# A graph layer on one core: the sums of edges spread evenly between the counted tiles, and one load per chunk

## The chip, the cores and the metric

The kernel runs on one core of a Trainium2 chip. The metric is the device time of one execution in microseconds (us). The engines are TensorE (PE; its weight loads are shown as PEld), VectorE (DVE), ScalarE (ACT), GpSimd (POOL) and SyncE (SP).

## The reference

There are 6250 nodes and 206,250 edges, sorted by their destination; both have 128 features in float32. Two blocks follow each other, each behind a layer norm and added to its input. The first is a graph convolution, the second sums the attributes of the edges into their destinations and runs a small network on the result:

```python
h = relu(layernorm(x))
H = batchnorm(h @ W.T + b)
dinv = rsqrt(1 + segment_sum(ones, dst))
out = segment_sum(H[src] * (dinv[src] * dinv[dst])[:, None], dst) + H * dinv[:, None] ** 2
x = x + relu(out)
h = relu(layernorm(x))
agg = segment_sum(edge_attr, dst)
y = relu(concat([h, agg, u[0] for each node]) @ W1 + b1)
x = x + relu(y @ W2 + b2) @ W3 + b3
```

## The kernel before, in words

The kernel has a head (degrees, first layer norm, linear map, batch norm; the scaled H is written to a table in HBM and kept as `table_sb` in SBUF), a main loop, and a last block (second layer norm and the network). The change is to the main loop, with small parts in head and last block.

**What the main loop sums.** The edges are cut into three blocks of 108 groups; a group is 640 edges, five tiles (`GT`) of 128. A chunk takes four groups (`CG`) of each block, so 20 tiles (`CT`) per block, and there are `S` = 27 chunks s. For all 60 tiles of a chunk the attributes are summed into their destinations. For 20 of them (block 1) the table rows of the sources are gathered from HBM and summed; for the other 40 the rows are not gathered but counted: `build(d, q)` (line 975) makes, by one matmul of two one-hot matrices, the counts of how often each table row is wanted by each destination of tile q, and `multiply` (line 990) multiplies the counts with the table. d is a dense half of a chunk (d = 2s and 2s + 1, 20 tiles each, `DN` = 54).

**The engines.** VectorE makes the one-hot matrices: `make_quad` (lines 871 and 876) `lo_hot` and `key_hot` for four tiles, two quads ahead at most; `make_hot` (line 885) `attr_hot` and `rows_hot` for the sums; `make_place` (903). TensorE builds the counts in PSUM, two tiles (a pair) at a time; ScalarE copies a pair to `counts_sb` (`save_pair`, line 821). The multiplies of half d run between the builds of half d + 1, from its fifth tile on, three after each build and four after the last one. `sum_chunk(a)` (line 1010) sums the attributes of four groups: 20 matmuls of 128 x 128 attributes with four one-hot matrices of 32 columns, which stand side by side in the array; in float32 each is two instructions, so a run has 40. `sum_rows(s, t)` (line 1024) does the same for gathered tile t, four matmuls or eight instructions. ScalarE saves the sums (`save_sums`), TensorE places them into a window of 96 nodes (`place_sums`, line 1038, and `place_product`, line 1047), VectorE adds the window to `acc` (`add`, line 926) and joins the two parts of a product (`join`, line 910).

**The order** is written out by hand on each engine, in 10 steps b per chunk, one quad each. TensorE has `sum_chunk` at the end of steps 2, 5 and 8 and `sum_rows` at 1, 3, 4, 6 and 8 (`SUM_AT`, `ROWS_AT`). Steps 0 and 5 are the first four tiles of a half, without multiplies. VectorE makes, between quad b = 0 and quad b = 1, also `rows_hot`, the first `attr_hot`, a join and a place.

**The loads.** SP loads attributes group by group, 320 KB each, into six buffers (`ATTRS`), as sums set them free (line 800). GpSimd issues the gathers, four indirect transfers per tile (line 809), into five buffers, one per tile of a chunk.

**The weights** w1, w2 and w3 of the last block are loaded in the head with all others, and `b1u` (the bias with u) is made there, by a matmul at line 523.

## Time and profile before

| | |
|---|---|
| median of 3 runs | 1002.13 us (1002.13 to 1002.94) |
| the profiled execution | 1001.47 us, span 999.7 us |
| busy in the span | PE 830.7 us (83%), DVE 586.0 (59%), ACT 527.7 (53%), POOL 621.0 (62%) |
| mean granted TensorE clock | 0.932 of 2.4 GHz |
| moved by DMA | 158.08 MB |

Times of rows are in us from the span's start. A matmul is shown from its start to its modelled end, and the next one begins before it ends; so the pace is read from start to start. The wait in square brackets is idle time of the engine just before, with what ended it.

### The profile page before, as it was taken

Reading aid. Unit: us, or ns where it says so; the run is one execution under the profiler, and the core shown is the slowest. Engines: PE = TensorE matmul, PEld = TensorE weight load, DVE = VectorE, ACT = ScalarE, POOL = GpSimd, SP = SyncE. Lnnn points to the kernel's source line nnn. Section 1 sums busy time; section 2 is a strip of 40 time slices with the busy share of each in tenths; the row PEclk is TensorE's granted clock in tenths of the full one; section 3 lists DMA queues with packets and bytes.
Section 4 is the critical chain, followed back from the end, with each engine's and each line's share of the span. In section 5 each row is a group of like instructions: output and inputs, shape, how many; then the busy total and the mean of one; then the engine's idle time right before and its main releaser. Section 6 shows DMA issues by size and latency. Waiting matters only on the chain. (4 is left out here: it accounts for less than half of the span.)

```text
span 999.7 us, 23602 instructions
## 1 busy us (share of the span) xinstructions
PE 830.7 (83%) x9338; PEld 662.0 (66%) x9338; DVE 586.0 (59%) x1266; ACT 527.7 (53%) x922; POOL 621.0 (62%) x592
## 2 busy tenths in 40 slices
PE   1795152799999999999999999999999999998487
PEld 0663131587777777777787777777777787776255
DVE  5995865455555545555545556555655654653944
ACT  0383061455655555555555655555555555553685
POOL 2000116777777777777777777777777777752514
PEclk9987555899999999999999999999999999999889
DMA  6000043655665565566655665555566655652203
GB/s 186 24 2 1 2 129 101 198 185 190 206 205 182 183 199 186 185 207 207 209 175 189 206 202 181 189 192 184 192 207 209 206 184 182 204 172 73 59 22 108
DMA packets 87593, 158.08 MB, mean 158 GB/s; under 512 B 15414, under 2 KB 35188, under 8 KB 87484
## 3 DMA queue, kind: packets, MB, share of 16 engines
q1 hardware_dynamic: 70204, 121.12, 36.5%
q0 software_dynamic: 17280, 35.42, 12.5%
q8 instruction: 78, 1.28, 0.5%
q14 instruction: 31, 0.25, 0.1%
HBM read 150.08 MB, written 6.41 MB: 157 GB/s over the span
## 5 line engine op out<-in xcount | busy, mean ns | idle before, releaser
L809 POOL DMA_INDIRECT gathered<-scaled_h_table,index x540 | 565.0, 1046 | 171.8 <-issue 162.2
L821 ACT CAST counts_sb<-ps_counts 128x588 fp32r<-128x588 f32 x540 | 386.6, 730 | 316.6 <-PE ps_counts L975 316.6
L990 PE MATMUL ps_product<-table_sb,counts_sb 128*120 128x256 f32 x2646 | 465.7, 315 | 0.3 <-ACT counts_sb L821 0.3
L990 PEld LDWEIGHTS ps_product<-table_sb,counts_sb 128*120 128x120 f32 x2646 | 391.0, 188 | 2.3 <-ACT counts_sb L821 0.6
L975 PE MATMUL ps_counts<-key_hot,lo_hot 128*128 128x294 bf16 x1080 | 307.6, 307 | 66.8 <-DVE key_hot L876 64.8
L876 DVE TENSOR_TENSOR key_hot<-key,iota_key 128x1176 bf16<-128x1176 f16 x270 | 205.9, 763 | 0.0
L926 DVE TENSOR_TENSOR acc<-acc,ps_product 128x96 f32 (+1 forms) x135 | 37.1, 275 | 284.7 <-PE ps_product L1038 163.0
L975 PEld LDWEIGHTS ps_counts<-key_hot,lo_hot 128*128 128x128 bf16 x1080 | 104.4, 101 | 144.2 <-ACT counts_sb L821 71.5
L871 DVE TENSOR_TENSOR lo_hot<-src_lo,iota_lo 128x512 bf16<-128x512 f16 x270 | 113.3, 420 | 37.4 <-PE ps_counts L975 36.4
L1010 PE MATMUL ps_sums<-attr,attr_hot 128*32 128x128 f32 x2160 | 72.3, 280 | 0.4 <-DMA attr<-in_edge_attr_dram 0.4
L1010 PEld LDWEIGHTS ps_sums<-attr,attr_hot 128*32 128x32 f32 x2160 | 57.2, 112 | 11.9 <-issue 8.0
L1024 PE MATMUL ps_sums<-gathered,rows_hot 128*32 128x128 f32 x1080 | 57.5, 285 | 7.8 <-DMA gathered<-scaled_h_table,index 7.8
L601 POOL MEMSET acc<- 128x6346 f32 x1 | 5.4, 5386 | 88.8 <-issue 88.8
L885 DVE TENSOR_TENSOR attr_hot<-rel,iota_w 128x640 f32<-128x640 int16 x54 | 44.3, 821 | 14.2 <-PE ps_sums L1010 14.2
L840 ACT COPY sums_sb<-ps_sums 128x128 f32<-128x128 f32 (+1 forms) x81 | 25.5, 315 | 31.2 <-PE ps_sums L1010 31.2
L1150 POOL TENSOR_TENSOR x_ring<-xs,b_rows 128x512 f32<-128x512 f32 (+1 forms) x13 | 15.7, 1207 | 38.7 <-DVE y_ring L1204 33.8
L1024 PEld LDWEIGHTS ps_sums<-gathered,rows_hot 128*32 128x32 f32 x1080 | 23.6, 109 | 22.6 <-DMA gathered<-scaled_h_table,index 8.7
L1038 PE MATMUL ps_product<-place_hot,sums_sb 128*128 128x96 f32 x216 | 38.1, 278 | 0.0
L1010 PE MATMUL ps_sums<-attr,rows_hot 128*32 128x128 f32 x1080 | 35.1, 275 | 0.0
L1038 PEld LDWEIGHTS ps_product<-place_hot,sums_sb 128*128 128x128 f32 x216 | 30.9, 191 | 5.5 <-issue 5.5
L1010 PEld LDWEIGHTS ps_sums<-attr,rows_hot 128*32 128x32 f32 x1080 | 27.8, 110 | 3.7
L156 DVE TENSOR_TENSOR deg_hot<-rel,iota_deg 128x5760 bf16<-128x5760 int16 x9 | 28.2, 3146 | 2.1 <-PE ps_low L188 2.0
(193 smaller groups left out, 688.8 us busy)
## 6 DMA issues: line engine op xcount, KB each, us to landing
attr<-in_edge_attr_dram SPq DMA_DIRECT2D x324, 320.0 KB, 4.6
gathered<-scaled_h_table,index POOLq DMA_INDIRECT x540
scaled_h_table<-row_ring SPq DMA_DIRECT2D x12, 256.0 KB, 2.3
xs<-in_x_dram SPq DMA_DIRECT2D x12, 256.0 KB, 5.3
out_dram<-y_ring SPq DMA_DIRECT2D x12, 256.0 KB, 2.3
raw_d<-in_dst_dram SPq DMA_DIRECT2D x1, 540.0 KB
raw_s<-in_src_dram SPq DMA_DIRECT2D x1, 540.0 KB
raw_d<-in_dst_dram SPq DMA_DIRECT2D x1, 265.0 KB
```

Source lines behind the costliest of these rows:

```text
L156: v.tensor_tensor(hot[b % 2][:], offsets.unsqueeze(2).to_broadcast(whole), iota_deg[:].unsqueeze(1).to_broadcast(whole), ALU.is_equal).the ...
L809: pool.indirect_dma_start(gathered[:, t, g, :], None, table, bass.IndirectOffsetOnAxis(ap=index[:, s * CG + g, t:t + 1], axis=0),).then_in ...
L821: act.copy(counts_sb[d % 2][:, :, 2 * k * WT:(2 * k + 2) * WT] .rearrange("p h (t n) -> p t h n", n=WT), ps_counts[n % 2][:, :, 0:KEYS].re ...
L871: v.tensor_tensor(lo_hot[:, n % 2], src_lo[:, tiles].rearrange("p (b c) -> p b c", c=2).unsqueeze(2) .to_broadcast(whole), iota_lo[:].unsq ...
L876: v.tensor_tensor(key_hot[:, n % 2], key[:, tiles].rearrange("p (b c) -> p b c", c=2).unsqueeze(2) .to_broadcast(whole), iota_key[:].unsqu ...
L885: return v.tensor_tensor(target[:], offsets.unsqueeze(2).to_broadcast(whole), iota_w[:].unsqueeze(1).to_broadcast(whole), ALU.is_equal)
L926: v.tensor_tensor(win, win, new, ALU.add).then_inc(added, 1)
L975: pe.matmul(ps_counts[n // 2 % 2][:, c, 0:KEYS], lo_hot[:, b, half, :, c], key_hot[:, b, half, :, c], start=True, stop=True).then_inc(buil ...
L990: ins = pe.matmul(ps_product[d % 2][0:CP, 0:2 * P], counts_sb[d % 2][:, h, :], table_sb[:, h, :, :].rearrange("p a f -> p (a f)"), start=( ...
L1010: ins = pe.matmul(ps_sums[g * W:(g + 1) * W, 1, 0:P], hot[:, g * GT + t, :], attr[:, (a * CG + g) % ATTRS, t * P:(t + 1) * P], start=(t == ...
L1024: ins = pe.matmul(ps_sums[g * W:(g + 1) * W, 0, 0:P], rows_hot[:, g * GT + t, :], gathered[:, t, g, :], start=(t == 0), stop=(t == GT - 1))
L1038: ins = pe.matmul(ps_product[place_bank(n)][:, first:first + WC], sums_sb[:, k, :], place_hot[:, n % 2, :], start=True, stop=True)
```

## The change

- TensorE runs through a chunk in 20 pairs p of builds. A list, `SUMS`, puts one step of sums behind each pair: five steps of attribute sums for each of three sets of groups (`sum_attr(a, t)`, four matmuls), and the five steps of row sums at pairs 5, 6, 12, 13 and 19.
- The places move to pairs 3, 4, 7, 14 and 15; ScalarE's savings and VectorE's one-hot matrices move with them. `rows_hot` and the join follow quad b = 1, the first `attr_hot` of a chunk is made at b = 7 of the chunk before.
- The row sums are saved by themselves (`save_rows`, semaphore `rows_saved`), no longer with the third attribute sums.
- The attributes of a chunk's block (four groups, 1.3 MB) come by one transfer into one of two halves of eight buffers.
- The gathers have four buffers, used in turn.
- w1, w2 and w3 are loaded by SP at the start of the last block, ahead of x; the matmul for `b1u` follows TensorE's first transposes there. The statistics' small tiles (mean, var, rstd, shift) are allocated per block.

```diff
-        SUM_AT, ROWS_AT = (2, 5, 8), (1, 3, 4, 6, 8)
+        ATTRS = 8
+        GATHERS = 4
+        SUMS = ([(0, t) for t in range(GT)] + [(3, 0), (3, 1)] + [(1, t) for t in range(GT)] + [(3, 2), (3, 3)] +
+                [(2, t) for t in range(GT)] + [(3, 4)])
...
+                                if a >= 2:
+                                    sp.wait_ge(summed, a - 1)
+                                first = (r * GB + s * CG) * GE
+                                groups = min(CG, FULL - r * GB - s * CG)
+                                held = a % 2 * CG
+                                sp.dma_start(attr[:, held:held + groups, :],
+                                             edge_attr[first:first + groups * GE, :]
+                                             .rearrange("(g p t) f -> p g (t f)", p=P, t=GT)).then_inc(attr_in[a % 2], 16)
...
-                                    if s >= 1:
-                                        pool.wait_ge(rows_used, (s - 1) * GT + t + 1)
+                                    n = s * GT + t
+                                    if n >= GATHERS:
+                                        pool.wait_ge(rows_used, n - GATHERS + 1)
...
+                            def save_rows(s):
+                                act.wait_ge(rows_used, GT * (s + 1))
+                                if s >= 1:
+                                    act.wait_ge(placed, place_no("rows", s - 1) + 1)
+                                act.copy(sums_sb[:, 0, :], ps_sums[:, 0, 0:P]).then_inc(rows_saved, 1)
...
+                                for p in range(2 * PAIRS):
+                                    save_pair(2 * s + p // PAIRS, p % PAIRS)
+                                    if p == 0 and s >= 1:
+                                        save_rows(s - 1)
+                                    if p == 5:
+                                        save_sums(3 * s)
+                                    if p == 10 and s >= 1:
+                                        save_low(2 * s - 1)
+                                    if p == 12:
+                                        save_sums(3 * s + 1)
+                                    if p == 19:
+                                        save_sums(3 * s + 2)
+                                        save_low(2 * s)
...
+                            make_attr_hot(0)
                             for s in range(S):
                                 for b in range(2 * QUADS):
                                     make_quad(2 * QUADS * s + b)
-                                    if b == 0:
+                                    if b == 1:
                                         make_rows_hot(s)
-                                        make_attr_hot(3 * s)
                                         if s >= 1:
                                             join(2 * s - 2)
...
+                                    if b == 7 and s < S - 1:
+                                        make_attr_hot(3 * s + 3)
...
+                            def sum_attr(a, t):
+                                if t == 0:
...
+                                for g in range(CG):
+                                    ins = pe.matmul(ps_sums[g * W:(g + 1) * W, 1, 0:P], hot[:, g * GT + t, :],
+                                                    attr[:, (a * CG + g) % ATTRS, t * P:(t + 1) * P],
+                                                    start=(t == 0), stop=(t == GT - 1))
+                                if t == GT - 1:
+                                    ins.then_inc(summed, 1)
...
+                                for p in range(2 * PAIRS):
+                                    d = 2 * s + p // PAIRS
+                                    for q in (p % PAIRS * 2, p % PAIRS * 2 + 1):
                                         build(d, q)
                                         if d >= 1 and q in PART:
                                             multiply(d - 1, PART[q])
+                                    what, t = SUMS[p]
+                                    if what < 3:
+                                        sum_attr(3 * s + what, t)
+                                    else:
+                                        sum_rows(s, t)
+                                    if p == 3 and s >= 1:
+                                        place_sums(3 * s - 1)
+                                    if p == 4 and s >= 1:
+                                        place_product(2 * s - 2)
+                                    if p == 7:
+                                        place_sums(3 * s)
+                                    if p == 14:
+                                        place_sums(3 * s + 1)
+                                    if p == 15 and s >= 1:
+                                        place_product(2 * s - 1)
...
+                    sp.dma_start(w1_sb[:], w1.rearrange("(k p) n -> p k n", p=P)).then_inc(w_in, 16)
+                    sp.dma_start(w2_sb[:], w2).then_inc(w_in, 16)
+                    sp.dma_start(w3_sb[:], w3).then_inc(w_in, 16)
                     for c in range(CHUNKS - 1):
...
+                        if c == 0:
+                            pe.wait_ge(w_in, 48)
+                            pe.matmul(ps_3[0][:, 0:1], w1_sb[:, 2, :], U, start=True, stop=True).then_inc(b1u_done, 1)
```

## Rows read from the trace of the kernel before

**Rows 1.** Stretch of chunks 2 to 26: busy time of each engine, granted clock, DMA.

```profile
core 0: us, PE busy (x) PEld busy (x) DVE busy (x) ACT busy (x) POOL busy (x), PEclk, DMA share, GB/s
223.90:906.40 682.50, 636.65 (x7752) 523.91 (x7750) 381.42 (x873) 382.57 (x626) 518.43 (x494) 0.99 0.59 192
```

**Rows 2.** TensorE's timeline: first build of chunk 2 and of chunk 26.

```profile
223.90 0.31 PE L975 MATMUL ps_counts<-key_hot,lo_hot 128*128 128x294 bf16 x1
...
879.37 0.31 PE L975 MATMUL ps_counts<-key_hot,lo_hot 128*128 128x294 bf16 x1
```

**Rows 3.** TensorE's timeline of one chunk: start, duration, line, operation, count, wait.

```profile
524.28 0.94 PE L975 MATMUL ps_counts<-key_hot,lo_hot 128*128 128x294 bf16 x4
526.96 0.29 PE L975 MATMUL ps_counts<-key_hot,lo_hot 128*128 128x294 bf16 x1 [1.73 <-DVE key_hot L876]
...
531.38 0.30 PE L975 MATMUL ps_counts<-key_hot,lo_hot 128*128 128x294 bf16 x1
...
531.97 1.30 PE L1010 MATMUL ps_sums<-attr,attr_hot 128*32 128x128 f32 x40
533.20 0.31 PE L975 MATMUL ps_counts<-key_hot,lo_hot 128*128 128x294 bf16 x1
...
538.79 0.69 PE L975 MATMUL ps_counts<-key_hot,lo_hot 128*128 128x294 bf16 x4
539.41 1.30 PE L1010 MATMUL ps_sums<-attr,attr_hot 128*32 128x128 f32 x40
...
541.77 0.30 PE L975 MATMUL ps_counts<-key_hot,lo_hot 128*128 128x294 bf16 x1
...
542.28 0.31 PE L975 MATMUL ps_counts<-key_hot,lo_hot 128*128 128x294 bf16 x1
...
542.87 0.42 PE L1024 MATMUL ps_sums<-gathered,rows_hot 128*32 128x128 f32 x8
543.22 0.31 PE L975 MATMUL ps_counts<-key_hot,lo_hot 128*128 128x294 bf16 x1
...
545.22 0.36 PE L1038 MATMUL ps_product<-place_hot,sums_sb 128*128 128x96 f32 x2
...
554.00 0.29 PE L975 MATMUL ps_counts<-key_hot,lo_hot 128*128 128x294 bf16 x1 [1.73 <-DVE key_hot L876]
```

**Rows 4.** Weight loads of TensorE, same chunk, ahead of and behind sum and place.

```profile
542.86 0.16 PEld L1024 LDWEIGHTS ps_sums<-gathered,rows_hot 128*32 128x32 f32 x8
543.22 0.10 PEld L975 LDWEIGHTS ps_counts<-key_hot,lo_hot 128*128 128x128 bf16 x1 [0.20 <-issue]
...
545.10 0.30 PEld L1038 LDWEIGHTS ps_product<-place_hot,sums_sb 128*128 128x128 f32 x2
```

**Rows 5.** VectorE's timeline around the wait that ends at 526.96.

```profile
524.61 0.82 DVE L885 TENSOR_TENSOR attr_hot<-rel,iota_w 128x640 f32<-128x640 int16 x1
...
526.06 0.76 DVE L876 TENSOR_TENSOR key_hot<-key,iota_key 128x1176 bf16<-128x1176 f16 x1
```

**Rows 6.** The gathers: all of them (ns, first and last start), and one.

```profile
L809 POOL DMA_INDIRECT gathered<-scaled_h_table,index x540: 940/947/2111, 163.4 to 891.6; - x180
...
527.26 1.39 POOL L809 DMA_INDIRECT gathered<-scaled_h_table,index  x1 [0.30 <-issue]
```

**Rows 7.** Stretches right behind the wait in two chunks, columns as in rows 1.

```profile
361.90:365.30 3.40, 3.40 (x17) 3.08 (x17) 0.68 (x1) 1.14 (x2) 2.69 (x3) 0.50 0.22 60
...
826.10:829.50 3.40, 3.34 (x15) 3.03 (x16) 0.93 (x2) 0.85 (x2) 2.49 (x4) 0.50 0.38 132
```

**Rows 8.** The tile attr: its transfers' issues (ns), who waited, landing.

```profile
L800 SPq DMA_DIRECT2D attr<-in_edge_attr_dram x324: 327/430/1821, 162.6 to 896.2; - x162
...
  PE ps_sums L1010: 0.4, 1
...
DMA to landing us min/median/max: 3.4/4.6/6.0
```

**Rows 9.** Start of the last block: TensorE, VectorE; and the weights' loads in the head.

```profile
916.97 0.65 PE L1258 MATMUL ps_t<-ident,acc 128*128 128x128 f32 x4 [1.23 <-PEq L788]
...
919.40 0.69 DVE L1175 TENSOR_TENSOR conv_ring<-ps_t,self_ring 128x512 f32<-128x512 f32 x1 [0.54 <-POOL self_ring L1141]
...
w_sb<-in_L_gnn_W_dram SPq DMA_DIRECT2D x2, 64.0 KB, 4.9
```

**Rows 10.** TensorE's timeline in chunk 0: the first row sums.

```profile
171.57 0.66 PE L1024 MATMUL ps_sums<-gathered,rows_hot 128*32 128x128 f32 x8 [4.03 <-DMA gathered<-scaled_h_table,index]
```

More of the change, by code:

```diff
@@ L210, in gnn_kernel @@
             stats = sb("stats", [P, NB, 6], scope=scope)
+            mean, var, rstd, shift = (sb(n, [P, NB], scope=scope) for n in ("mean", "var", "rstd", "shift"))
             bstats = sb("bstats", [P, CHUNKS, 6], scope=scope)
@@ L387, in _ @@
                     link(ins)
[L388 removed]
+                    layer_norm_stats(v, link, stats, mean, var, rstd, shift, var_ok, root_ok, norm_ok)
                     v.wait_ge(w_turned, 1)
@@ L522, in _ @@
                     pe.wait_ge(wg_ready, 1)
-                    pe.matmul(ps_small[:, 448:449], w1_sb[:, 2, :], U, start=True, stop=True).then_inc(b1u_done, 1)
                     pe.wait_ge(src_read, SRC_TURNS)
@@ L776, in _ @@
                             pool.dma_reset()
-                            for s in (attr_hots, rows_hots, sums_saved, place_hots, placed, added, *gather_in):
+                            for s in (attr_hots, rows_hots, sums_saved, rows_saved, place_hots, placed, added, *gather_in):
                                 pool.sem_clear(s)
@@ L792, in _, with attr_loads @@
                                 s, r = a // 3, BLOCK_OF[a % 3]
-                                for g in range(CG):
-                                    n = a * CG + g
-                                    if n >= ATTRS:
-                                        sp.wait_ge(summed, (n - ATTRS) // CG + 1)
-                                    group = r * GB + s * CG + g
-                                    rows = attr_last if group >= FULL else edge_attr[group * GE:(group + 1) * GE, :]\
-                                        .rearrange("(p t) f -> p (t f)", t=GT)
-                                    sp.dma_start(attr[:, n % ATTRS, :], rows).then_inc(attr_in[n % ATTRS], 16)
+                                if a >= 2:
[6 more added lines that the diff above has]
+                                             .rearrange("(g p t) f -> p g (t f)", p=P, t=GT)).then_inc(attr_in[a % 2], 16)
+                                for g in range(groups, CG):
+                                    sp.dma_start(attr[:, held + g, :], attr_last).then_inc(attr_in[a % 2], 16)
+                        def attr_loads(a):
+                            loads = 0
+                            for k in range(a % 2, a + 1, 2):
+                                loads += 1 + CG - min(CG, FULL - BLOCK_OF[k % 3] * GB - k // 3 * CG)
+                            return 16 * loads
                         @block.gpsimd
@@ L834, in save_sums @@
                                 act.wait_ge(summed, a + 1)
-                                if a % 3 == 2:
-                                    act.wait_ge(rows_used, GT * (a // 3 + 1))
                                 if a >= 1:
                                     act.wait_ge(placed, attr_place(a - 1) + 1)
-                                first = 0 if a % 3 == 2 else 1
-                                act.copy(sums_sb[:, first:, :], ps_sums[:, first:, 0:P]).then_inc(sums_saved, 1)
-                            for s in range(S):
-                                for b in range(2 * QUADS):
-                                    d = 2 * s + b // QUADS
-                                    for k in range(2):
-                                        save_pair(d, b % QUADS * 2 + k)
-                                    if b == 0 and s >= 1:
-                                        save_sums(3 * s - 1)
-                                    if b == 2:
+                                act.copy(sums_sb[:, 1, :], ps_sums[:, 1, 0:P]).then_inc(sums_saved, 1)
@@ L1002, in sum_chunk @@
                                 hot = rows_hot if r == 1 else attr_hot
-                                if a >= 1:
-                                    pe.wait_ge(sums_saved, a)
                                 for g in range(CG):
-                                    n = a * CG + g
-                                    pe.wait_ge(attr_in[n % ATTRS], 16 * (n // ATTRS + 1))
-                                for t in range(GT):
-                                    for g in range(CG):
-                                        ins = pe.matmul(ps_sums[g * W:(g + 1) * W, 1, 0:P],
-                                                        hot[:, g * GT + t, :],
-                                                        attr[:, (a * CG + g) % ATTRS, t * P:(t + 1) * P],
-                                                        start=(t == 0), stop=(t == GT - 1))
@@ L1179, in _ @@
                     link(add_conv(CHUNKS - 1))
-                    layer_norm_stats(v, link, stats, var_ok, root_ok, norm_ok)
+                    layer_norm_stats(v, link, stats, mean, var, rstd, shift, var_ok, root_ok, norm_ok)
+                    v.wait_ge(b1u_done, 1)
+                    v.tensor_tensor(b1u[:], ps_3[0][:, 0:1], B1, ALU.add)
                     for s in range(CHUNKS + Y_AT):
```

90 lines of the change are left out of this document (35 added, 55 removed).

## The prediction

> **What bounds the kernel now.** I read the page first, then the summed stretch of the main loop, then TensorE's timeline of one chunk, and last what stands still in it. The loop over the 27 chunks is where the time is. In the stretch of chunks 2 to 26, which runs from the first build of chunk 2 [rows 2] to the end of chunk 26 at 906.4, TensorE is busy 636.65 of 682.5 us, VectorE and ScalarE 381 and 383, GpSimd 518 [rows 1]. So TensorE's order of work sets the loop. One chunk, from one stall to the next, takes 554.00 - 526.96 = 27.04 us [rows 3]. The average over the stretch is 682.5 / 25 = 27.30, because four chunks run longer (see the clock, below).
>
> In that chunk the reader is to see one large hole: four builds that are followed by no multiply, 524.28, and then 1.73 us in which TensorE waits for key_hot [rows 3]. VectorE was late with that quad, since it made rows_hot, attr_hot (0.82 us each) and a join ahead of it: attr_hot starts at 524.61 and the missing key_hot only at 526.06, to be there at 526.82 [rows 5]. From the first of the four builds to the next chunk's 526.96 are 2.68 us. Four bare builds take 0.53 (538.79 to 539.41 is 0.62 with the 0.09 of the way into a sum, which is priced below). So 2.15 us a chunk are stall here (0.25 of it between the four builds, which span 0.94 where the others span 0.69), and about 0.05 more goes to the slow restart: 2.2 us are the most that a new order can win back per chunk. It has no other hole of that kind.
>
> A second thing keeps nearly the same pace: GpSimd issues 540 gathers from 163.4 to 891.6 [rows 6], 1.35 us each with the pause between them, or 27.0 us for the 20 of a chunk. Only the first chunk shows TensorE waiting for gathered rows at length [rows 10].
>
> **The change part by part.**
>
> *The stall goes.* The new order puts a group of eight sum matmuls behind each pair of builds, also behind the pairs without a multiply, makes the first attr_hot of a chunk three of its ten steps earlier and rows_hot and the join one quad later. I walked VectorE's queue through the new order with its durations. The quad that was late can start when the last build of the chunk before is done. It needs 1.1 us, and TensorE asks for it only after four multiplies, four builds and three sums, over 2 us later. Behind it stand rows_hot, join and the place (1.2 us) and the next quad, which TensorE asks for 3.4 us later still. ScalarE needs 0.73 us per pair where the tightest pair offers about 0.9. I find no wait left: -2.2 us a chunk. Ends: 0 if a new wait takes its place, 2.2.
>
> *The sums are cut up.* Before, 15 of the 20 steps of sums in a chunk ran as three runs of 40 matmul instructions, and one of the five row groups stood right behind such a run: seven separate groups. After, there are 20. The price of a group: a tile of one build and three multiplies takes 542.28 - 541.77 = 0.50 us, the next one, with a group of eight behind it, 543.22 - 542.28 = 0.94. The group costs 0.44 [rows 3]. A run of 40 costs 533.20 - 531.38 - 0.50 = 1.32. So the other 32 instructions cost 0.88, 0.22 for eight, and each group pays 0.22 us for going in and out. It is seen in the weight loads: the first load for a sum begins at 542.86, together with its matmul at 542.87, whereas the load for a place begins at 545.10, 0.12 us ahead of its matmul at 545.22; and behind the sum the next build's load stands 0.20 us idle (543.22) [rows 3, 4]. Thirteen more groups a chunk: 13 x 0.22 = +2.86 us. Two ends for this price: 0.13, if the way in (0.09) were the wait that the first instruction of each old group carries, which most new groups lack, and 0.22. The place carries waits too and shows no such gap, so I take 0.22.
>
> The Trainium skill, "TensorEngine Tiling (Array Packing)", Key Properties, says that a change of tiling mode drains the engine, while a change of tile within the mode does not. By it each of the 13 new groups drains twice, with or without a wait, and the sum is the one above; by the wait alone it would be that of the second rival. The rows decide nothing on groups without a wait, since none runs here.
>
> *The places* stay as many, but all five follow a sum now. One lasts 0.36 us [rows 3]; between 0 and 0.3 for the chunk, I take +0.1.
>
> *A chunk* is then 27.04 - 2.2 + 2.86 + 0.1 = 27.80 us.
>
> *The clock.* In four chunks a stretch right behind the stall ran at 0.50 of the clock, 1.2 instead of 2.4 GHz (the first and the last of the four are shown) [rows 7]. They are what lifts the mean to 27.30, some 1.6 us each. Without the stall I expect none, so all 25 chunks take 27.80: 695.0 against 682.5, +12.5 us.
>
> *Chunks 0 and 1.* The first sum now stands behind the first pair and needs a whole load of 1.3 MB; row sums 0 and 1 are wanted together, and tile 1's rows come 5.4 us (four gathers) after tile 0's, which TensorE had at 171.57 [rows 10]. The clock is at half there. Placing the 20 pairs between the landings at 171.6, 177, 182, 187 and 192, chunk 0 ends 1 to 3 us later than now; chunk 1 then costs 27.8 where it cost 26.6. I take +2.4 for both; ends 0 and 6.
>
> *One load per chunk.* SP issues 81 transfers (and two more for the last group) where it issued 324 at 0.43 us. Nothing waited for them but one matmul, 0.4 us [rows 8], so nothing is won. The load of a chunk starts when the sums two chunks back are done, which in the new order is 12 to 13 us before it is needed. Four loads of 320 KB, issued 0.44 us apart, land within 1.3 + 6.0 = 7.3 us of the first issue. I take 0; SP has nothing else queued behind these loads.
>
> *Four gather buffers for five.* GpSimd may run four tiles ahead, 21 us at its pace; the uneven use (pairs 5, 6, 12, 13, 19) and a tile's own four gathers take about 11 us of that. In steady running TensorE is now the slower one, so GpSimd waits and nobody waits for it: 0.
>
> *The weights and b1u move* from the head, where VectorE's statistics cover both, to the final block: SP issues three loads ahead of the x loads, and TensorE waits for all three after its first transposes (916.97), with the bias matmul and the first product behind the wait, and the second set of transposes behind these. Loads of 64 KB took 4.9 us [rows 9], in other traffic. With 3.5 us they are there at 920.4; bias matmul, product (about 0.9) and transposes (0.45) put VectorE's second conv_ring at 921.8 instead of 919.40. Some 0.4 us of idle time there is absorbed: +2.0. Ends: 0 and 3.8. At the loop's end a sum covers the copy that the last multiplies wait for: -0.3.
>
> *Sum.* On the profiled execution's 1001.47 us (span 999.7): 12.5 + 2.4 + 2.0 - 0.3 = +16.6, 1018 us. The median of the runs shown, 1002.13, is 0.7 us above the profiled one.
>
> **The rivals.**
>
> *The groups are cheaper than I say, and it gets faster.* If only the way out is paid (0.13 instead of 0.22) the chunk is 27.80 - 13 x 0.09 = 26.6 us, and the 25 chunks 666: 1001.5 - 16.5 + 4 = 989 us. It decides from a price of 0.17: there the stall, the dips and the added groups cancel. For it: no group without a wait is in the trace. Against it: the place's waits cost nothing. GpSimd may hold this case up, which leads to the next.
>
> *The gathers set the pace, and nothing changes.* If TensorE needs under 27.0 us, the 20 gathers of a chunk are what is left, at 20 x 1.35: some 1000 to 1004 us. A gather alone takes 0.94 us, but 1.39 beside key_hot at 527.26 [rows 6], so the pace follows VectorE's work, which isn't less. By "SBUF — State Buffer", section "SBUF: two separate sides", in the Trainium skill, GpSimd can't write a transfer's descriptors while some VectorE operations run; that agrees with the longer gathers and would keep this floor. It bites only below 27.0.
>
> *A new wait takes the stall's place.* VectorE does all joins, adds and places in order, and blocks in each until TensorE has placed; an added 0.3 to 1 us per chunk gives 1025 to 1043. For it: each chunk has some 20 such waits. Against it: the walk above leaves about a microsecond or more at most of them.
>
> *The load of 1.3 MB comes late.* At 14 us instead of 7, TensorE waits 1 to 2 us at each of 81 chunks: 1100 us and more. Against it: the landing times of rows 8, and 5 us of slack.
>
> **How the numbers follow.** Forecast case 0.74; cheaper groups 0.10; gathers set the pace 0.05; a new wait 0.08; late load 0.03. The likeliest gives 1018 us, its own range from the ends (0.25 us a chunk is 6 us; chunks 0 and 1, and the last block, some 3 each) is 1008 to 1029. Within 0.2% is about what a measurement of this kernel can tell from no change, 1000.1 to 1004.1. Slower holds forecast, new wait and late load, less a little: 0.84; same 0.06; faster 0.10. For eight in ten the range takes in the new wait's nearer half: 1006 to 1034.
>
> **What would show it.** Right: in steady chunks no wait for key_hot behind the first four builds; 20 groups of eight sum matmuls, each 0.44 us more than a bare pair; a chunk of 27.6 to 28.0 us; full clock from chunk 2 on; GpSimd's gathers waiting for row sums; no matmul waiting for attr. Second conv_ring of the last block some 2 us later after its start. Wrong: groups without a wait that begin their weight loads during the multiply before; a TensorE that waits for gathers in each chunk; sums_sb or key_hot appearing as what ends TensorE's idle time.

## The result, and the profile after

The changed kernel takes 1022.85 us (median of 8 runs, 1021.38 to 1030.12) where the kernel before takes 1002.57 (8 runs beside it, 1002.08 to 1004.8): a ratio of 1.0208, interval 1.0185 to 1.0232. The profiled execution took 1022.04 us with a span of 1020.0, 20.6 us more than the profiled one of before. The forecast was 1018 in a range of 1006 to 1034.

Where the 20.3 us of span went, by the starts of the same instructions in the two traces:

| part | before | after | difference | forecast |
|---|---|---|---|---|
| up to the first build of chunk 2 | 223.90 | 225.11 | +1.2 | +2.4 |
| chunks 2 to 26 | 682.50 | 697.75 | +15.25 | +12.5 |
| from there to the first transposes of the last block | 10.56 | 10.15 | -0.4 | -0.3 |
| last block, from its first transposes to the end | 82.73 | 86.99 | +4.3 | +2.0 |

The first view is the summed stretch of chunks 2 to 26, with the columns of [rows 1], and three stretches of the last block's start.

```profile
core 0: us, PE busy (x) PEld busy (x) DVE busy (x) ACT busy (x) POOL busy (x), PEclk, DMA share, GB/s
225.11:922.86 697.75, 697.75 (x7754) 497.02 (x7750) 390.53 (x871) 381.24 (x652) 498.58 (x494) 1.00 0.59 187
...
932.00:934.60 2.60, 0.65 (x4) 0.42 (x4) 0.56 (x2) 0.00 (x0) 1.88 (x3) 1.00 0.25 76
934.60:941.40 6.80, 4.54 (x10) 2.58 (x11) 1.36 (x3) 2.22 (x7) 2.31 (x3) 0.50 0.91 260
941.40:950.00 8.60, 7.38 (x31) 3.92 (x30) 8.45 (x25) 7.21 (x22) 6.81 (x5) 1.00 0.70 193
```

TensorE has no idle time left in the 25 chunks, 697.75 of 697.75 us, at a granted clock of 1.00; before it was busy 636.65 of 682.5. It became 46 us less idle and the loop 15 us longer. The share of busy time therefore says nothing good here: the new busy time is the price of the groups, which the next view shows in one chunk (TensorE, start and duration; to be held against [rows 3]).

```profile
559.67 0.42 PE L1029 MATMUL ps_sums<-gathered,rows_hot 128*32 128x128 f32 x8
560.03 0.43 PE L982 MATMUL ps_counts<-key_hot,lo_hot 128*128 128x294 bf16 x2
560.39 0.43 PE L1015 MATMUL ps_sums<-attr,attr_hot 128*32 128x128 f32 x8
560.75 0.43 PE L982 MATMUL ps_counts<-key_hot,lo_hot 128*128 128x294 bf16 x2
561.12 0.42 PE L1015 MATMUL ps_sums<-attr,attr_hot 128*32 128x128 f32 x8
561.47 0.31 PE L982 MATMUL ps_counts<-key_hot,lo_hot 128*128 128x294 bf16 x1
...
561.97 0.31 PE L982 MATMUL ps_counts<-key_hot,lo_hot 128*128 128x294 bf16 x1
562.01 0.62 PE L997 MATMUL ps_product<-table_sb,counts_sb 128*120 128x256 f32 x3
562.56 0.42 PE L1015 MATMUL ps_sums<-attr,attr_hot 128*32 128x128 f32 x8
562.92 0.30 PE L982 MATMUL ps_counts<-key_hot,lo_hot 128*128 128x294 bf16 x1
...
587.94 0.43 PE L982 MATMUL ps_counts<-key_hot,lo_hot 128*128 128x294 bf16 x2
```

The chunk lasts 587.94 - 560.03 = 27.91 us, and so does every one of chunks 2 to 26. The four builds at its start are followed at once, with no wait in square brackets. The tile that starts at 561.47 has no group and lasts 0.50; the next one, with a group behind its multiplies, lasts 562.92 - 561.97 = 0.95. This group is the third of its load and has no semaphore to wait for, and yet it costs 0.45. In the weight loads (PEld) the picture of [rows 4] stands again:

```profile
572.31 0.16 PEld L1015 LDWEIGHTS ps_sums<-attr,attr_hot 128*32 128x32 f32 x8
572.66 0.10 PEld L982 LDWEIGHTS ps_counts<-key_hot,lo_hot 128*128 128x128 bf16 x1 [0.20 <-issue]
```

The first load for the sum, at 572.31, does not run ahead of its matmul, which begins at 572.31 too, and the build's load behind it finds 0.20 us of idle time.

Now who waits for whom, from the list of waits (engine, tile and line, what it waited for: us in total, times, longest), and the row of the gathers on the page.

```profile
POOL gathered L812 <- PE ps_sums L1029: 47.3, 42, 2.0
...
PE ps_counts L982 <- DVE key_hot L881: 19.2, 1, 19.2
```

```profile
L812 POOL DMA_INDIRECT gathered<-scaled_h_table,index x540 | 546.0, 1011 | 206.3 <-issue 151.4
...
L1015 PE MATMUL ps_sums<-attr,attr_hot 128*32 128x128 f32 x2160 | 116.6, 288 | 3.6 <-DMA attr<-in_edge_attr_dram 3.6
```

The wait for key_hot is left once, at the loop's very start; before there were 29 such waits with 64.8 us, 18.5 of it at the loop's start. GpSimd waits for TensorE, 42 times. The 3.6 us for attributes are one wait, in chunk 0. The last view is the start of the last block, TensorE's timeline, after and (below the dots, against [rows 9]) before.

```profile
933.01 0.65 PE L1275 MATMUL ps_t<-ident,acc 128*128 128x128 f32 x4 [1.26 <-PEq L782]
936.86 0.59 PE L1280 MATMUL ps_three<-cols,w_sb 128*128 128x1 f32 x2 [3.20 <-DMA w_sb<-in_L_gnn_W_dram]
937.30 2.05 PE L1284 MATMUL ps_two<-acc,w_sb 128*128 128x512 f32 x2
939.15 1.06 PE L1275 MATMUL ps_t<-ident,acc 128*128 128x128 f32 x4
940.00 1.75 PE L1284 MATMUL ps_two<-acc,w_sb 128*128 128x512 f32 x2
941.59 0.60 PE L1275 MATMUL ps_t<-ident,acc 128*128 128x128 f32 x4
...
917.45 1.02 PE L1264 MATMUL ps_two<-acc,w_sb 128*128 128x512 f32 x2
918.31 0.60 PE L1258 MATMUL ps_t<-ident,acc 128*128 128x128 f32 x4
918.75 1.02 PE L1264 MATMUL ps_two<-acc,w_sb 128*128 128x512 f32 x2
```

The wait for the weights is 3.20 us, and behind it the bias matmul takes 0.44, the first product 1.85 and the second set of transposes 0.85 from start to start. Before, a product took 918.31 - 917.45 = 0.86 and a set of transposes 0.44 at this place. The second conv_ring began 940.32 - 933.01 = 7.31 us after the first transposes, where it began 2.43 us after them before [rows 9].

### The profile page after: what moved, and what is told of

Same layout as the page of the kernel before. It is cut to its first block and busy times, and to the rows that moved or that the text cites. A ratio compares the mean times of both kernels' runs of the same rounds, so it can differ in the third digit from the quotient of the medians.

```text
span 1020.0 us, 23249 instructions
## 1 busy us (share of the span) xinstructions
PE 896.8 (88%) x9338; PEld 631.8 (62%) x9338; DVE 596.3 (58%) x1266; ACT 527.5 (52%) x949; POOL 602.0 (59%) x592
## 3 DMA queue, kind: packets, MB, share of 16 engines
q0 software_dynamic: 17280, 35.42, 12.5%
## 5 line engine op out<-in xcount | busy, mean ns | idle before, releaser
L812 POOL DMA_INDIRECT gathered<-scaled_h_table,index x540 | 546.0, 1011 | 206.3 <-issue 151.4
L824 ACT CAST counts_sb<-ps_counts 128x588 fp32r<-128x588 f32 x540 | 393.5, 729 | 364.6 <-PE ps_counts L982 361.3
L997 PE MATMUL ps_product<-table_sb,counts_sb 128*120 128x256 f32 x2646 | 486.2, 313 | 0.0
L982 PEld LDWEIGHTS ps_counts<-key_hot,lo_hot 128*128 128x128 bf16 x1080 | 99.7, 101 | 122.5 <-issue 63.6
L1015 PE MATMUL ps_sums<-attr,attr_hot 128*32 128x128 f32 x2160 | 116.6, 288 | 3.6 <-DMA attr<-in_edge_attr_dram 3.6
L1015 PEld LDWEIGHTS ps_sums<-attr,attr_hot 128*32 128x32 f32 x2160 | 42.8, 108 | 56.1 <-issue 34.0
L1015 PE MATMUL ps_sums<-attr,rows_hot 128*32 128x128 f32 x1080 | 57.5, 285 | 0.0
L1045 PE MATMUL ps_product<-place_hot,sums_sb 128*128 128x96 f32 x216 | 43.6, 304 | 0.0
L915 DVE TENSOR_TENSOR product<-ps_product,product_low 120x128 f32<-120x128 f32 x54 | 15.5, 287 | 31.4 <-ACT product_low L833 31.4
L1015 PEld LDWEIGHTS ps_sums<-attr,rows_hot 128*32 128x32 f32 x1080 | 21.2, 108 | 19.1
```

The source lines that it names most:

```text
L812: pool.indirect_dma_start(gathered[:, n % GATHERS, g, :], None, table, bass.IndirectOffsetOnAxis(ap=index[:, s * CG + g, t:t + 1], axis=0) ...
L824: act.copy(counts_sb[d % 2][:, :, 2 * k * WT:(2 * k + 2) * WT] .rearrange("p h (t n) -> p t h n", n=WT), ps_counts[n % 2][:, :, 0:KEYS].re ...
L982: pe.matmul(ps_counts[n // 2 % 2][:, c, 0:KEYS], lo_hot[:, b, half, :, c], key_hot[:, b, half, :, c], start=True, stop=True).then_inc(buil ...
L997: ins = pe.matmul(ps_product[d % 2][0:CP, 0:2 * P], counts_sb[d % 2][:, h, :], table_sb[:, h, :, :].rearrange("p a f -> p (a f)"), start=( ...
L1015: ins = pe.matmul(ps_sums[g * W:(g + 1) * W, 1, 0:P], hot[:, g * GT + t, :], attr[:, (a * CG + g) % ATTRS, t * P:(t + 1) * P], start=(t == ...
L1045: ins = pe.matmul(ps_product[place_bank(n)][:, first:first + WC], sums_sb[:, k, :], place_hot[:, n % 2, :], start=True, stop=True)
```

## The experiments

Two questions were to be settled. Is it the number of separate groups that sets the chunk, at 0.22 us each? And was the stall worth 2.2 us, or would GpSimd's gathers have kept the pace anyway? A chunk is called undisturbed below where TensorE doesn't wait for gathered rows in it. Times of runs are medians; the kernel before took 1002.55, 1002.85 and 1003.36 us beside the three sets of runs.

**Five groups.** The changed kernel with the sums of a chunk in five runs, everything else as it is.

```diff
-        SUMS = ([(0, t) for t in range(GT)] + [(3, 0), (3, 1)] + ...
+        SUMS = {1: [(0, t) for t in range(GT)], 5: [(3, 0), (3, 1)], 11: [(1, t) for t in range(GT)],
+                13: [(3, 2), (3, 3)], 18: [(2, t) for t in range(GT)] + [(3, 4)]}
...
-                                    what, t = SUMS[p]
+                                    for what, t in SUMS.get(p, ()):
```

> The changed kernel, with its 20 steps of sums put behind 5 pairs instead of 20: runs of five attribute steps behind pairs 1, 11 and 18, row steps in twos behind 5 and 13, the fifth behind the last run. Theory A (each group pays 0.22 us for going in and out of the sums' form of matmul): 15 groups fewer save 3.3 us of the 27.9 us of a chunk, so TensorE needs 24.6. The 20 gathers of a chunk take at least 24.9 us and took 27.0 in the kernel before, so a chunk of 25 to 27 us and 960 to 1000 us in all. Rival B (the time went to waits that the new order made, or to the larger loads): the chunk stays near 27.9 us and the time within 10 us of 1022. Rival C (the gathers set the pace whenever TensorE needs less than 27.0): a chunk of 27.0 us, TensorE waiting for gathered rows, 998 to 1004 us.

1000.82 us (999.48 to 1004.73), ratio 0.9986 (0.9972 to 0.9999). An undisturbed chunk takes 24.43 us, as the price of groups has it. But few are undisturbed: they run from 24.43 to 30.1 us and average 27.03 over chunks 2 to 25, for TensorE now waits for GpSimd. From the list of waits and the page of this kernel:

```profile
PE ps_sums L1029 <- DMA gathered<-scaled_h_table,index: 49.8, 24, 3.7
```

```profile
L812 POOL DMA_INDIRECT gathered<-scaled_h_table,index x540 | 567.7, 1051 | 171.7 <-issue 160.9
```

The gathers run back to back from 163.5 to 894.5 us, 27.1 us for twenty. So both are true: a group costs 0.22 us of entry and exit, and below some 27 us a chunk the gathers hold TensorE.

**Eleven groups.** The same with eleven runs of one or two steps each (pairs 1, 3, 4, 5, 8, 10, 11, 12, 15, 17 and 18).

```diff
+        SUMS = {1: [(0, 0), (0, 1)], 3: [(0, 2), (0, 3)], 4: [(0, 4)], 5: [(3, 0), (3, 1)], 8: [(1, 0), (1, 1)],
+                10: [(1, 2), (1, 3)], 11: [(1, 4)], 12: [(3, 2), (3, 3)], 15: [(2, 0), (2, 1)], 17: [(2, 2), (2, 3)],
+                18: [(2, 4), (3, 4)]}
```

> The changed kernel with its 20 steps of sums in 11 groups, mostly of two steps. Theory A (0.22 us per group): 9 groups fewer, 2.0 us less per chunk, TensorE needs 25.9; 975 to 1000 us, according to whether the gathers keep up. Rival B (waits or loads of the new order): near 1022 us. Rival C (gathers set the pace below 27.0): 998 to 1004 us, the same as with five groups.

1005.26 us (1001.72 to 1008.23), ratio 1.0025 (1.0006 to 1.0045). The undisturbed chunk is 25.91. With 5, 11 and 20 groups the chunk is 24.43, 25.91 and 27.91: 0.25 us for each of the first six groups more and 0.22 for each of the next nine. (These differences hold more than the groups; they are divided in the section on the prediction.) About every fifth chunk lasts 32 to 33 us, with waits of up to 5.1 us for gathered rows (31.2 us in 10 waits).

**Full width.** To see whether the price comes from the four tiles of 32 columns or from cutting up the sums as such, each step of sums is one matmul of 128 columns in place of the four of 32. Which part of the sums is left out is said in the expectation.

```diff
-                                for g in range(CG):
-                                    ins = pe.matmul(ps_sums[g * W:(g + 1) * W, 1, 0:P], hot[:, g * GT + t, :], ...
+                                four = hot[:, CG * t:CG * t + CG, :].rearrange("p g n -> p (g n)")
+                                ins = pe.matmul(ps_sums[:, 1, 0:P], four, attr[:, a * CG % ATTRS, t * P:(t + 1) * P],
+                                                start=(t == 0), stop=(t == GT - 1))
```

> The changed kernel, with each step of sums made by one matmul with 128 columns of the one-hot matrix (two instructions) instead of four with 32 columns side by side (eight instructions). It leaves out three quarters of the attributes and rows. The array's time per step is the same, two passes of 0.11 us. Theory A (0.22 us is paid for going into and out of the form with 32 columns): a step costs 0.22 to 0.25 us instead of 0.44, weights are loaded ahead, and TensorE's bare chunk falls from 27.9 to about 23.7 us. Rival (the 0.22 us is paid for any change of operands, or for the float32 weights): a step still costs about 0.44 and a bare chunk 27.9 us. The time itself is then held by the gathers, about 1000 us under A, 1022 under the rival.

The undisturbed chunk is 23.23 us. A group on TensorE's timeline of this kernel:

```profile
625.10 0.38 PE L1028 MATMUL ps_sums<-gathered,rows_hot 128*128 128x128 f32 x2
625.32 0.29 PE L982 MATMUL ps_counts<-key_hot,lo_hot 128*128 128x294 bf16 x1
```

It costs 0.22 us to the next build, in twenty groups as before, so the other 0.22 goes with the narrow form. Divided by TensorE's starts, the twenty groups hold 4.04 of the 4.68 us between 27.91 and 23.23. The five places hold 0.51: from a place's first instruction to its second are 0.19 us behind a narrow sum and 0.09 behind a matmul of full width. The single run took 1007.67 us all the same, since TensorE waited 77.3 us for gathered rows.

**Half of the gathers, three times.** To take GpSimd out of the question, half of a tile's gathers are left out, in the kernel with five groups and in the kernel before; a third one comes below.

```diff
-                                    for g in range(CG):
+                                    for g in range(CG // 2):
                                         pool.indirect_dma_start(
```

> The version with five groups, with two of the four gathers of each tile left out (the two loaded rows stand in for the others). If the gathers' issue on GpSimd is what holds that version at 27.0 us a chunk, each chunk now takes TensorE's 24.4 us: 1001 - 26 x 2.6 = about 933 us. If another wait holds it, the time stays near 1000 us.

> The kernel before, with the same half of the gathers left out. The prediction held that TensorE's order alone sets the loop before the change: then the chunk stays at 27.0 us, and the time within 6 us of 1002. If the gathers set the kernel's pace (both have 27.0 us a chunk), the chunk falls below 26.5 us and the time below 990.

With five groups: 924.47 us, ratio 0.9216 (0.9184 to 0.9247). Every steady chunk takes 24.43, as these starts of two chunks on TensorE's timeline show, and GpSimd waits for TensorE:

```profile
630.74 0.95 PE L982 MATMUL ps_counts<-key_hot,lo_hot 128*128 128x294 bf16 x4
...
655.17 0.30 PE L982 MATMUL ps_counts<-key_hot,lo_hot 128*128 128x294 bf16 x1
```

```profile
POOL gathered L812 <- PE ps_sums L1029: 300.6, 79, 5.9
```

The kernel before gains next to nothing from it: 995.49 us, ratio 0.9929 (0.9905 to 0.9953). Its chunk stays 27.03 with the wait of 1.74 us for key_hot, and the 7 us come from chunks 0 and 1 (chunk 2 begins at 216.96, was 223.90). So TensorE's order did bound the kernel before, with the gathers right behind it, and both bounds had to fall together for a gain.

**The stall alone.** The kernel before with the new order of VectorE only: the first attr_hot at step 7 of the chunk before, rows_hot and the join behind quad 1.

```diff
+                            make_attr_hot(0)
...
-                                    if b == 0:
+                                    if b == 1:
                                         make_rows_hot(s)
-                                        make_attr_hot(3 * s)
...
+                                    if b == 7 and s < S - 1:
+                                        make_attr_hot(3 * s + 3)
```

> The kernel before, with VectorE's order alone taken from the changed one: rows_hot and the join follow the second quad of a chunk, and the first attr_hot is made three steps earlier. TensorE's order, loads and buffers are those of before. Theory A: the stall of about 2.2 us per chunk and the four dips of the clock go, and no group is added: TensorE needs 24.8 us a chunk and the time falls to between 950 us (if the gathers keep up with 25 us) and 998 us (if they hold 27.0). Rival B (the stall would come back at another wait): within 5 us of 1002.

> The kernel before with VectorE's order alone changed (stall taken away, seven groups), and half of the gathers left out. With all gathers it was slower than the kernel before, 1015.7 us, while TensorE's undisturbed chunk was 25.6 us. If the gathers alone held it, every chunk now takes 25.6 us and the time is 995.5 (the kernel before with half the gathers) - 26 x 1.5 - 4 for the dips = about 953 us. If VectorE's new order costs time by itself, it stays above 985 us.

It was slower: 1015.66 us (1010.52 to 1017.76), ratio 1.0121 (1.0083 to 1.0159), against every expectation. The wait for key_hot in the loop is gone and an undisturbed chunk takes 25.6, but few are: from the list of waits and the page,

```profile
PE ps_sums L1026 <- DMA gathered<-scaled_h_table,index: 48.5, 23, 4.6
```

```profile
L809 POOL DMA_INDIRECT gathered<-scaled_h_table,index x540 | 582.9, 1079 | 171.8 <-issue 161.3
```

The same 540 gathers took 582.9 us instead of 565.0 (mean 1079 instead of 1046 ns), and the last began at 910.4 instead of 891.6. With half of the gathers this kernel took 954.55 us in one run, and a chunk 604.33 - 578.71 = 25.62:

```profile
578.71 0.31 PE L977 MATMUL ps_counts<-key_hot,lo_hot 128*128 128x294 bf16 x1 [0.35 <-ACT counts_sb L821]
...
604.33 0.31 PE L977 MATMUL ps_counts<-key_hot,lo_hot 128*128 128x294 bf16 x1 [0.34 <-ACT counts_sb L821]
```

So the gathers alone held it. The row shows a second thing: with VectorE in time, the four bare builds wait 0.35 us for ScalarE's copies, and the stall's removal is worth 27.03 - 25.62 = 1.4 us by itself. From the first of these builds (577.42) to 578.71 are 1.29 us, where four bare builds take 0.53. These 0.8 of the 2.2 are won only where sums stand between the builds, as in the change.

**The weights alone.** The kernel before, with w1, w2 and w3 loaded in the last block and the matmul for b1u moved there.

```diff
                 def _(sp):
+                    sp.dma_start(w1_sb[:], w1.rearrange("(k p) n -> p k n", p=P)).then_inc(w_in, 16)
+                    sp.dma_start(w2_sb[:], w2).then_inc(w_in, 16)
+                    sp.dma_start(w3_sb[:], w3).then_inc(w_in, 16)
...
+                        if c == 0:
+                            pe.wait_ge(w_in, 48)
+                            pe.matmul(ps_3[0][:, 0:1], w1_sb[:, 2, :], U, start=True, stop=True).then_inc(b1u_done, 1)
```

> The kernel before, with only the loads of w1, w2, w3 and the matmul for b1u moved from the head to the start of the last block, as in the changed kernel. From the two traces: the stretch from the end of the loop to the end is 97.1 us in the changed kernel against 93.3, and the part of it up to the last block's start 0.4 shorter, so the move should cost 4.2 us: about 1006.5 us. The prediction's own figure was 2.0 us, about 1004.5 us. If the 4.2 us belong to something else in that stretch, it is within 1 us of 1002.

1008.37 us, ratio 1.0053 (1.0034 to 1.0072), +5.8 us where 4.2 were expected. TensorE's timeline:

```profile
920.66 0.65 PE L1257 MATMUL ps_t<-ident,acc 128*128 128x128 f32 x4 [1.23 <-PEq L779]
925.07 0.58 PE L1262 MATMUL ps_three<-cols,w_sb 128*128 128x1 f32 x2 [3.76 <-DMA w_sb<-in_L_gnn_W_dram]
925.52 2.05 PE L1266 MATMUL ps_two<-acc,w_sb 128*128 128x512 f32 x2
```

The wait of 3.76 us and the slow product stand here too, and the last block is 5.1 us longer than before (1008.5 - 920.66 = 87.8 against 82.7). The rest of the difference is ahead of the loop's steady part (chunk 2 begins 1.6 us later) and in the loop, whose dips of the clock differ from trace to trace.

**The weights late.** The changed kernel, and the one with five groups, with TensorE waiting for w1 only behind its second set of transposes, w2 and w3 loaded behind x and the matmul for b1u behind the loop over the blocks.

```diff
+                        if c == 1:
+                            pe.wait_ge(w1_in, 16)
+                        if c >= 1:
+                            sum_agg(c - 1)
+                    sum_agg(CHUNKS - 1)
+                    pe.matmul(ps_3[0][:, 0:1], w1_sb[:, 2, :], U, start=True, stop=True).then_inc(b1u_done, 1)
+                    pe.wait_ge(w_in, 32)
```

> The changed kernel with its 20 groups, and the last block as in the version with late weights: TensorE waits for w1 alone, after two sets of transposes; w2, w3 behind x. Here TensorE sets the loop, so the time should vary little between runs. The last block was 84.0 us with this order and 87.0 without: 1022.9 - 3.0 = about 1020 us. If the last block's length depends on what precedes it, within 1 us of 1022.9.

> The version with five groups, and in the last block TensorE waits for w1 alone before its first product, after two sets of transposes; w2 and w3 are loaded behind x, the matmul for b1u stands behind the loop. If the wait for all three weights and the slow clock behind it cost the 4 us seen in the last block, this gives back 3 to 4 us: 996 to 998 us. If not, 1001 us as with five groups alone.

In the changed kernel it won 3.1 us (3.9 when each is taken against the kernel before beside it): 1019.73 us (1019.12 to 1020.13), ratio 1.0165 (1.0148 to 1.0182). The wait shrank to 0.57 us, and the second conv_ring came 2.44 us after the first transposes, as in the kernel before:

```profile
932.89 1.96 PE L1282 MATMUL ps_t<-ident,acc 128*128 128x128 f32 x8 [1.23 <-PEq L782]
935.42 2.07 PE L1274 MATMUL ps_two<-acc,w_sb 128*128 128x512 f32 x2 [0.57 <-DMA w_sb<-in_L_gnn_W_dram]
```

With five groups it took 1003.87 us (995.45 to 1007.72), ratio 0.9994 (0.9967 to 1.002), where a gain was expected. In the profiled execution the last block was 2.9 us shorter than with five groups alone, but TensorE waited 61.1 us for gathered rows in place of 49.8. Where the gathers set the pace, single runs lie up to 12 us apart, and 3 us at the end can't be seen in them. No version that does the whole work clearly beat the kernel before.

**Four loads for one.** The changed kernel with four transfers of 320 KB in place of one of 1.3 MB.

```diff
-                                sp.dma_start(attr[:, held:held + groups, :],
+                                for g in range(groups):
+                                    sp.dma_start(attr[:, held + g, :],
```

> The changed kernel, with the attributes of each chunk and block loaded by four transfers of 320 KB instead of one of 1.3 MB, into the same two halves of the buffers, started by the same waits. The prediction costs the one load at nothing: 1022.9 us as the changed kernel, within 2. If the large transfer delays sums or gathers, this is faster by more than 3 us; if the fewer issues gain something, slower by more than 3.

1023.59 us, ratio 1.0206 (1.0189 to 1.0223), against 1.0208 of the change. The size of the transfers moves nothing, since nobody waits for them.

## Why the prediction was right, and where it missed

TensorE's starts divide an undisturbed chunk into three parts: the sums, with what a group costs on the way in and out; the places; and the builds and multiplies, with their waits. (The interval ahead of a group counts to the sums as far as it is longer than ahead of a build, which is 0.12 us behind a multiply and 0.14 behind a build.) Times are us of one chunk, rounded; groups of sums are counted as in the prediction.

| kernel | groups | places behind a sum | sums | places | builds and multiplies | chunk |
|---|---|---|---|---|---|---|
| before | 7 | 3 | 6.01 | 1.51 | 19.50 | 27.02 |
| changed | 20 | 5 | 8.90 | 1.72 | 17.30 | 27.91 |
| eleven groups | 11 | 3 | 6.85 | 1.50 | 17.55 | 25.91 |
| five groups, half of the gathers | 5 | 0 | 5.49 | 1.19 | 17.76 | 24.43 |
| stall alone, half of the gathers | 7 | 3 | 6.02 | 1.50 | 18.10 | 25.62 |

*The stall goes, -2.2.* It went; no wait for key_hot is left in the steady loop, and builds and multiplies take 2.2 us less. The full 2.2 came only in the new order (1.4 alone, by the kernel with the stall alone and half of the gathers). The 27.03 - 24.43 = 2.60 between the kernel before with half of the gathers and the one with five groups are 1.7 of builds and multiplies, 0.5 of two groups fewer and 0.3 of three places that no longer stand behind a sum.

*Thirteen more groups, +2.86.* Measured 8.90 - 6.01 = 2.89, or 0.22 a group; between five, eleven and twenty groups it is 0.23. It is confirmed from two more sides: groups without a wait cost 0.45 beside 0.22 in a long run, and groups of full width cost 0.22. The rival of cheaper groups (0.13; where the prediction speaks of the second rival, it is this first one) would have had the chunk at 26.6 and is refuted. The rule of the Trainium skill, "TensorEngine Tiling (Array Packing)", Key Properties, that a change of the tiling mode drains the engine, agrees with these rows, in which no wait is needed for the price.

*The places, +0.1, and the chunk, 27.80.* Measured 27.91. The places are the term that was too small, inside its ends of 0 and 0.3: they cost 0.21 more. The trace of before shows why, for three of its five places stand behind a sum already:

```profile
535.65 0.46 PE L1047 MATMUL ps_product<-place_hot,product 120*128 120x96 f32 x2
535.94 0.30 PE L975 MATMUL ps_counts<-key_hot,lo_hot 128*128 128x294 bf16 x1
...
545.41 0.29 PE L975 MATMUL ps_counts<-key_hot,lo_hot 128*128 128x294 bf16 x1
```

The place at 535.65, behind a sum, takes 0.29 us to the next build; the one at 545.22 [rows 3], behind a multiply, takes 0.19. Two more places behind a sum are two more times 0.10. The missing 0.11 us a chunk are 25 x 0.11 = 2.75 us, all of the loop's miss.

*The clock.* The dips went with the stall, as forecast: 1.00 over the loop. The other kernels bear it out. The loop of before with half of the gathers, which keeps its stall, still has four dips; with the stall gone and no waits for gathered rows there are none from chunk 2 on (four loads, weights late in the changed kernel, both other kernels with half of the gathers).

*Chunks 0 and 1, +2.4.* Measured +1.2, inside its ends of 0 and 6, but not by its steps. Chunk 1 gave +1.3, as forecast. Chunk 0 was to end 1 to 3 us later and did not: it ended at 197.20, before at 197.28, although its first build came 1.1 us later. The granted clock, taken at half, was 0.75 on the mean of chunk 0 (before 0.69), and TensorE's waits in it came to 7.4 us (before 9.2). The first build lies between 163.4 and 166.2 in the traces of all these kernels, so those 1.1 us are within the spread between traces, and the fit of the sum is in part luck.

*One load, four gather buffers, 0.* Both held. The kernel with four loads is the direct comparison for the first; for the second, only GpSimd waits (47.3 us), at a TensorE that never waits for it after chunk 0. No run changed the buffers alone.

*The last block, +2.0.* This is the step that was mis-sized most: +4.3, beyond its own upper end of 3.8. The weights landed 3.85 us after the first transposes where 3.43 was assumed; that is 0.4. The larger part is that the work behind the wait was priced at TensorE's rate before the change: bias matmul, product and transposes were to take 1.4 us to the second conv_ring and took 940.32 - 936.86 = 3.46, because the granted clock was 0.50 there, 1.2 GHz, from 934.6 to 941.4. Ahead of it TensorE had done four transposes and then stood idle, at 1.00. So the forecast of 1018 was short by 2.75 in the loop and by 2.3 here, and 1.2 too long in chunks 0 and 1.

The size differs from trace to trace. The block takes 86.5 to 87.8 us in the seven traces with these loads ahead of x, 84.0 and 84.7 in the two with the weights late, and 82.8 to 83.9 in the four with the weights loaded in the head. What made the clock fall isn't settled, and it isn't the wait for the weights alone. In the changed kernel with the weights late the clock is 0.50 from 932.4 on, ahead of a wait of only 0.57 us. In the kernel before with half of the gathers, which has no such wait, it is 0.50 from 908.7 to 915.4, around the first transposes at 909.9, and the block takes 83.9.

*The rival that the gathers set the pace* did not come true for the change, at 27.91, but is right at every chunk below 27: five groups, eleven groups, full width and the stall alone all waited for gathered rows. With five groups TensorE needs 2.6 us a chunk less than before, and 1000.82 for 1002.55 us is all that it gives.

*The rival of a new wait* is refuted in the changed kernel (TensorE is busy throughout), and true in the kernel with the stall alone, where it is the wait for gathered rows.

## What to carry to other kernels

Count each change of the array's form as paid work: 0.22 us in and out here, whether or not anything waits, so small matmuls of a narrow form belong together in runs. Before a stall of the busiest engine is taken out, work out the pace of the next one (here 20 gathers at 1.35 us, 27.0 for 27.04); what lies between the two is all there is to win. See too whether the change moves that pace: with the stall alone taken out, the same gathers took 17.9 us longer. And price the work behind a new wait at the clock that the engine may have there, not at the one it had.

## What the runs showed of the hardware

A gather's length depends on what VectorE does beside it. In the trace of before, the 166 gathers that met no VectorE instruction, or only an addition into acc, took 940 to 948 ns each; the 52 that met key_hot alone took 1077 to 1493, mean 1403. What decides is not the meeting but where it falls: in the changed kernel 71 gathers met key_hot alone and took 940 to 1329. Set the gather at 527.26 [rows 6] beside VectorE's timeline, and the next gather, which meets nothing:

```profile
527.07 0.76 DVE L876 TENSOR_TENSOR key_hot<-key,iota_key 128x1176 bf16<-128x1176 f16 x1
...
528.96 0.94 POOL L809 DMA_INDIRECT gathered<-scaled_h_table,index  x1 [0.30 <-issue]
```

key_hot was running when the gather began, and ended at 527.83; the gather ended at 528.65, 0.82 us later. In 537 of the 540 gathers of this trace, and 6055 of the 6210 in all traces of this case, the same sum holds within 0.02 us: a gather lasts 0.94 us, or until 0.82 us after the end of a lo_hot, key_hot, attr_hot or rows_hot that had begun before it, whichever is later. These four are the VectorE instructions of the loop that compare two tiles of SBUF; the additions and joins read PSUM, and place_hot compares a tile with one column. "SBUF — State Buffer", section "SBUF: two separate sides", in the Trainium skill, has GpSimd and VectorE share a port pair that one instruction of either holds to its end, of VectorE's also one with two SBUF inputs if GpSimd's reads SBUF; these ends agree with it.

That makes the order on VectorE a cost on GpSimd. In the kernel with the stall alone, 24 gathers met attr_hot, key_hot and lo_hot one after another and took 1557 ns on average, and 23 met attr_hot and key_hot and took 1389; in the kernel before, the 25 that met these two took 983. These 47 gathers are some 23 us longer than at 983 each, and all 540 together 17.9 us longer than before, so others became shorter. The longest, 18 gathers of 1708 to 1827 ns, began in the last 0.3 us of a key_hot with attr_hot right behind it, and ended 0.82 us after that attr_hot. VectorE's instructions are the same in both, only their order differs. No run moved one VectorE instruction at a time, so the sum above is read from these traces, not tested by itself.
